# Attention of a graph layer: the third group's low part moves from GpSimd to VectorE

## What was changed

VectorE subtracts for all four groups, in the order of the groups; ScalarE casts all four high parts from PSUM; `split` is gone, and GpSimd keeps only the small `shift`. TensorE waits on VectorE's one semaphore for every group. The tile `raw` stays allocated, as the preparation uses it.

```diff
@@ gpsimd @@
-            def split(t, u, g):
-                a, b = TG[g]
-                settled(pool, add_waits, (hi_ready, NG * t + g + 1))
-                nc.gpsimd.tensor_copy(PThi[u][:, a * P:b * P], raw[:, :]).then_inc(pool_hi, 1)
-                settled(pool, add_waits, (pool_hi, t + 1))
-                nc.gpsimd.tensor_tensor(PTlo[u][:, a * P:b * P], raw[:, :], PThi[u][:, a * P:b * P],
-                                        ALU.subtract).then_inc(pool_lo, 1)
-
             def iteration(t, u):
 
                 if live(t + 2):
                     shift(t + 2, u)
-                if live(t):
-                    split(t, u, 2)
@@ scalar, hi @@
-                if g == 2:
-                    settled(act, exp_waits, (pool_lo, t))
-                    nc.scalar.copy(raw[:, :], psT[g % 3][:, 0:(b - a) * P]).then_inc(hi_ready, 1)
-                    return
                 nc.scalar.copy(PThi[u][:, a * P:b * P], psT[g % 3][:, 0:(b - a) * P]).then_inc(hi_ready, 1)
@@ vector, iteration @@
                 if live(t):
+                    lo(t, u, 2)
                     lo(t, u, 3)
@@ tensor, turn @@
-                if g == 2:
-                    wait(pe, hi_ready, NG * (t - 1) + 3)
-                else:
-                    wait(pe, lo_ready, 3 * t + (g == 3))
+                wait(pe, lo_ready, NG * t + 1 if g == 3 else NG * (t - 1) + (g + 1 if g else NG))
@@ tensor, products @@
-                if g == 2:
-                    pe.wait_ge(pool_lo, t + 1)
-                else:
-                    pe.wait_ge(lo_ready, 3 * t + (1, 2, 0, 3)[g])
+                pe.wait_ge(lo_ready, NG * t + g + 1)
```

More of the change, by code:

```diff
@@ L206, in attention @@
         probs_ready, turned, hi_ready, lo_ready = sem("b_probs"), sem("b_turned"), sem("b_hi"), sem("b_lo")
-        pool_hi, pool_lo, exp_waits, add_waits = sem("b_pool_hi"), sem("b_pool_lo"), sem("b_exp_waits"), sem("b_add_waits")
+        exp_waits, add_waits = sem("b_exp_waits"), sem("b_add_waits")
         inverted, acc_ready, scale_ready, weighed = sem("b_inverted"), sem("b_acc"), sem("b_scale"), sem("b_weighed")
```

## The computation

```python
def _L0_gnn_ref(h, adj, W, a_w, a_b, fc_w, fc_b):
    Wh1 = h @ W[:IN_C]
    Wh2 = h @ W[IN_C:]
    s1 = Wh1 @ a_w
    s2 = Wh2 @ a_w
    e = s1[:, None] + s2[None, :] + a_b
    e = jnp.where(e >= 0, e, ALPHA * e)
    e = jnp.where(adj > 0, e, NEG_BIG)
    att = jax.nn.softmax(e, axis=1)
    return att @ (h @ fc_w + fc_b)
...
x = x + _L0_gnn_ref(_layernorm(x, axis=-1), adj, ...)
x = x + _L0_ffn_ref(_layernorm(x, axis=-1)[None], ...)[0]
x = x + _L1_gnn_ref(_layernorm(x, axis=-1), adj, ...)
x = x + _L1_ffn_ref(_layernorm(x, axis=-1)[None], ...)[0]
```

## The kernel as it stood

| | |
|---|---|
| Median of 3 runs | 1146.9 us (1146.87 to 1149.44) |
| The profiled execution: time, span | 1146.19 us, 1144.4 us |
| Mean granted clock of TensorE | 0.949 |
| Busy over the whole span | PE 1020.9 us (89%), DVE 757.1 (66%), ACT 610.4 (53%), POOL 354.6 (31%) |
| The loop over the tiles of the attention | about 80 to 370 us of the span |

### Its profile

One profiled execution on the slowest core, in us unless ns is written; L12 is line 12 of the kernel. 1 busy time (PEld: TensorE's weight loads), 2 busy tenths in 40 slices (PEclk: granted clock), 3 DMA queues, 4 the chain that ended last, 5 costly groups with the idle time before them and its releaser, 6 DMA issues. The chain is left out here.

```text
span 1144.4 us, 23391 instructions
## 1 busy us (share of the span) xinstructions
PE 1020.9 (89%) x7604; PEld 821.5 (72%) x7605; DVE 757.1 (66%) x1636; ACT 610.4 (53%) x923; POOL 354.6 (31%) x337
## 2 busy tenths in 40 slices
PE   5749999999999699798987999998399999999991
PEld 4539989998999579687754888887166666666661
DVE  5599999999993364865665566766355555555550
ACT  2767878787873477767642212112145555555541
POOL 0233232222322000009231044433224444444443
PEclk9759999999999689999999999999599999999996
DMA  9998787878720311220061799998523333333322
GB/s 373 243 287 251 229 254 223 256 223 260 221 87 1 115 74 38 80 81 26 1 119 47 186 241 239 243 244 264 215 38 52 55 55 48 53 55 55 48 45 23
DMA packets 72845, 161.64 MB, mean 141 GB/s; under 512 B 7376, under 2 KB 58960, under 8 KB 66768
## 3 DMA queue, kind: packets, MB, share of 16 engines
q1 hardware_dynamic: 48928, 97.85, 26.9%
q0 software_dynamic: 18128, 40.17, 20.0%
q10 hardware_dynamic: 5728, 22.81, 5.5%
HBM read 137.47 MB, written 45.49 MB: 160 GB/s over the span
## 5 line engine op out<-in xcount | busy, mean ns | idle before, releaser
L577 PE MATMUL PS<-G,PT 128*128 128x256 f16 x2028 | 234.4, 273 | 0.0
L577 PEld LDWEIGHTS PS<-G,PT 128*128 128x128 f16 x2028 | 198.9, 98 | 22.5
L1597 PE MATMUL PS<-W,X 128*128 x708 | 164.1, 382 | 4.3 <-DVE X L1753 4.3
L1769 DVE SCALAR_TENSOR_TENSOR own_H<-PS,w_unscale,own_H 128x1024 f32<-128x1024 f32 x59 | 75.7, 1284 | 97.8 <-PE PS L1597 97.8
L1597 PEld LDWEIGHTS PS<-W,X 128*128 128x128 f16 x708 | 69.5, 98 | 84.0 <-issue 7.4
L1523 PE MATMUL PS<-own_H,adj_room 128*128 128x256 f16 x572 | 129.3, 272 | 0.0
L1521 PE MATMUL PS<-own_H,adj_room 128*128 128x257 f16 x572 | 129.3, 273 | 0.0
L1617 PE MATMUL PS<-adj_room,X 128*128 x472 | 111.6, 380 | 0.2 <-issue 0.2
L561 PE MATMUL PS<-ident,probs 128*128 128x128 f32 x676 | 91.8, 283 | 21.1 <-ACT probs L321 15.8
L406 DVE SCALAR_TENSOR_TENSOR score<-S2low,S1low,S2row 128x3327 f32<-128x3327 f32 x25 | 106.5, 4260 | 0.0
L1842 POOL DMA_INDIRECT out_dram<-X,place_i x59 | 92.3, 1564 | 28.1 <-POOL X L1837 19.9
(11 more groups left out here) (280 smaller groups left out, 1854.4 us busy)
## 6 DMA issues: line engine op xcount, KB each, us to landing
adjf<-adj_dram SPq DMA_DIRECT2D x26, 1664.0 KB, 8.0
slot_rows<-blank SPq DMA_DIRECT2D x26, 1032.0 KB, 11.1
adj_room<-adjT_dram POOLq DMA_DIRECT2D x22, 832.0 KB, 10.5
W<-eW_dram ACTq DMA_DIRECT2D x8, 1024.0 KB, 4.7
adj_room<-eW_dram ACTq DMA_DIRECT2D x8, 1024.0 KB, 9.3
X<-slot_rows SPq DMA_DIRECT2D x59, 129.0 KB, 2.5
own_H<-eb_dram SPq DMA_DIRECT2D x8, 512.0 KB, 5.9
adj_room<-eW_dram ACTq DMA_DIRECT2D x8, 512.0 KB, 8.7
```

What stands on the lines that cost most here:

```text
L577: mm = nc.tensor.matmul(acc[u][:, 0:D], left, right, start=(j == 0 and n == 0), stop=(j == T - 1 and n == 2))
L1597: mm = nc.tensor.matmul(psHE[u][:, n * F1:(n + 1) * F1], left[u][:, k, :], W1[:, e, k, part, n * F1:(n + 1) * F1], start=(m == 0), stop=(m ...
```

## Measured

Slower: a run takes 1.1% more time than it did.

| | before | after |
|---|---|---|
| Median, runs taken side by side | 1146.88 us (1145.3 to 1149.44) | 1160.12 us (1159.4 to 1161.11) |
| Ratio after / before | | 1.0114, 95% interval 1.0094 to 1.0134 |
| Span of the profiled execution | 1144.4 us | 1158.3 us |

The account below looks back on a forecast made before the run. Took VectorE, full alongside TensorE in attention, to set the pace: 11.5 + 1.12 - 0.65 = about 12.0 us a tile, 23 x 0.47 = 10.8 us more. Predicted 1157.5 us, range 1151 to 1164.

Parts of the forecast that it names:

- TensorE and VectorE are full at once, and VectorE's work lengthens the tile: Attention stage: TensorE busy 57.29 and VectorE 56.40 of 57.5 us, so work added to VectorE lengthens the 11.5 us tile.
- the subtraction adds 1.12 us: VectorE, per attention tile: one added subtraction of 1024 columns, 1.12 us from its start to the next instruction's.
- the leaky step gives back 0.65 us: VectorE's leaky step, without GpSimd's subtraction: 3.5 to 3.7 us instead of median 4.24, saving 0.55 to 0.75 us.
- The lower bound: Low end, 3.5 us, of the expected undisturbed leaky step, beside the 3.48 us left after GpSimd's end.
- 23 tiles at 0.47 us make 10.8 us: Attention loop: about 23 tiles, each 0.47 us longer at about 12.0 us, add 10.8 us; nothing later gives it back.
- The last three tiles kept TensorE's pace: End of the attention loop: the last three tiles have no leaky step and should not lengthen.
- TensorE waits ahead of the last transposes: Attention tile: TensorE waits for VectorE, most likely before the last transposes, which need the first group's low part.
- The strongest way to the other side: VectorE gets back all 1.12 us as GpSimd held up more steps; TensorE's 11.5 us limits, 1146 us; chance of same 0.11.

## Afterwards

### Why the forecast of a slower kernel was right, and which terms were off

**The main cause.** In the attention's tile loop VectorE is the limit, and the change gives it one subtraction of 1024 columns more per tile, 1.12 us. It gets back 0.57 us in a typical tile, because its leaky step (two score operands in SBUF, 3327 columns) is no longer held up by GpSimd's subtraction: 3.67 instead of 4.24 us. The tile grows from 11.50 to 12.08 us, and the attention by 12.3 of the 13.9 us that lie between the two profiled executions. The medians lie 13.2 us apart. With half of the added subtraction left out, and everything else of the change in place, the tile was 11.55 us and the kernel took 1.0009 times (0.9996 to 1.0022) the time of before, against 1.0114 times with all of it.

**Step: TensorE and VectorE are full at once, and VectorE's work lengthens the tile.** Right. TensorE fell from 57.29 to 54.91 us busy in 57.5 us at a granted clock of 1.00. "Full at once" was nearly exact: with GpSimd's subtraction taken out of the kernel before, TensorE was busy 57.50 of 57.50 us and the tile stood at 11.35 us. So VectorE had set the pace before the change by 11.50 - 11.35 = 0.15 us a tile, and the first 0.15 us of any relief, and no more, would have counted.

**Step: the subtraction adds 1.12 us.** Right to the hundredth: the last two groups' low parts took 1.53 us together, the fourth alone had taken 0.41 us.

**Step: the leaky step gives back 0.65 us.** The mechanism was right, and the size holds on average by luck: two errors cancel. The forecast took the middle of 3.5 and 3.7 us for an undisturbed leaky step, where 3.67 us is right, so from the median of 4.24 us a typical tile gets back 0.57 us. But the median is not the mean: GpSimd held up the first three steps longer (5.55, 4.58 and 4.53 us). The 25 steps of full width took 106.5 us before and 91.9 us after (25 x 3.675), and the 14.6 us between them, over the 23 steps that were held up, are 0.64 us a step. The lower bound came from the 3.48 us that the step still took after GpSimd's end, and that is not its length alone: undisturbed it takes 3.67 us, as the shortest row of before already said. The difference of 0.19 us would be a start-up that a held-up step already has behind it; that reading is not shown by a run of its own. That GpSimd causes the hold-up was shown by adding to the kernel after, just ahead of each leaky step, a GpSimd subtraction whose result nobody reads: the step took 5.57 us, the tile grew by the same 1.90 us, and the kernel took 1206 us.

The hold-up goes both ways, as one pair of rows of the kernel before shows. GpSimd's smallest instruction, 0.19 us elsewhere, starts at 69.47 while a leaky step runs from 69.20 to 72.88, and ends with it:

```profile
69.20 3.68 DVE L406 SCALAR_TENSOR_TENSOR score<-S2low,S1low,S2row 128x3327 f32<-128x3327 f32 x1
```

```profile
69.47 3.46 POOL L254 TENSOR_SCALAR shift_by<-rowmax 128x1 f32<-128x1 f32 x1 [3.95 <-DVE rowmax L424]
```

The Trainium skill states this rule in "SBUF — State Buffer", section "Who interferes with whom": a VectorE instruction with two inputs in SBUF contends with a GpSimd instruction that reads SBUF, because its second input comes through a read interface that both engines share; the shared ports are an exclusive lock, and the order of issue decides who waits. The traces agree in both directions, 5.57 us for the leaky step and 3.46 us for GpSimd's. The same section says that a VectorE instruction with at most one SBUF input, outside the modes that use both of its ports, does not contend; by that rule the low parts, which read PSUM and one SBUF tile, should not change, and the trace agrees: 1.21 us at 261.29 of the trace before, with GpSimd's cast running from 261.65, and 1.21 us in the trace after, with GpSimd idle.

**Step: 23 tiles at 0.47 us make 10.8 us.** Right: 23 subtractions of 1.12 us less the 14.6 us make 11.2 us. By the starts of the leaky steps, 22 tiles grew by 0.49 us on average (11.54 to 12.02 us), 10.7 us; the 23rd lies in the pipeline's filling. The last three tiles kept TensorE's pace, as forecast: the 0.5 us less behind the last leaky step are that step itself, 4.12 us before and 3.67 us after. What the sum did not have is a wait for a DMA that was 0.95 us longer in this run (with half of the added subtraction left out it was as short as before), 0.4 us less ahead of the loop, and 2.0 us more behind the attention, which lies within the 5.2 us by which that part varies over the traces of six kernels with the same instructions there. So most of what the measured 1160.1 us lie above the forecast of 1157.5 us is not shown to be an effect of the change.

**Step: TensorE waits ahead of the last transposes.** Right: 0.56 and 0.46 us there in two tiles in a row. It was where the wait showed, not its cause. With the low part that it waits for moved ahead of the masked step, the wait moved to the first transposes (0.19 us), and the kernel was still 1.0064 times (1.0040 to 1.0088) as long as before. The 0.31 us a tile that this order gained came from VectorE's own wait between two dependent steps, which another instruction then filled.

**The strongest way to the other side,** that VectorE gets back all of the 1.12 us because GpSimd held up more of its steps, did not come: the masked step took 3.62 us before and after, and the low parts 1.21 us.

### What to carry to other kernels

When two engines are both over 95% busy in a stage, measure the work of each over one tile, by the starts of its instructions; what is moved onto the fuller one lengthens the tile by its start-to-start cost, and what is taken off it helps only down to the other engine's own sum (here 0.15 us). Work on GpSimd is not free for VectorE: compare a step's length where GpSimd ran into it with its shortest row, and take the shortest row, not the end-to-end remainder, as its undisturbed length; then add up what all the held-up steps lost, as their median leaves out the few long ones (0.57 against 0.64 us a step here). Two dependent steps in a row on a full engine hide a wait that an independent instruction between them can fill, here 0.31 us a tile.

### What the runs showed of the hardware that was not expected

The leaky step, where GpSimd holds it up, ends 3.47 to 3.50 us after GpSimd's row ends, in all 23 tiles where this happens in the kernel before (4.11 us with 0.63 us of overlap, 4.36 us with 0.88 us) and in the 23 tiles with the added GpSimd subtraction (5.56 us from 262.33, GpSimd until 264.41); undisturbed it takes 3.67 us. The start-to-start cost of a step whose result the next one needs was 3.91 us on average, and 3.59 us with an independent instruction behind it.
